# A fused two-layer block on one NeuronCore: the recurrence, router and shared-expert stage with a new order on every engine

## The edit

The arithmetic stays the same but for two details: the exponentials of the router are taken once, over all tiles, behind the loop (in it ACT only subtracts the maximum, with Identity), and the first column of `eku` is a constant 1, which makes the small copy at L948 needless. The rest is order, and who issues what:

- the two weights for keys and values and three rows of parameters are loaded first on ACT's queue, as contiguous rows that TensorE turns; ten other small loads move to SP (`small_in`, 10 times 16) and are waited for in step 2. TensorE turns only two of four weights before the loop;
- the loads of the experts are issued by SP two per step, behind the stores of the step, which move from ACT's queue to SP's;
- in a step every engine handles keys of tile k-1 before the exponentials of tile k; DVE finds the top four of tile k-4 before it normalises tile k-3 and before scan and reciprocal; GpSimd does the inverse root of the router's tile first;
- the shared chunks start one step earlier (step 4), `shared_down` starts in step 6 and is finished before the tables; a dummy activation asks for the Silu table right before the chunks, and one for the exponential's right behind them;
- `over` and `near` are computed by DVE in three instructions before the counts; before, GpSimd made them in four behind its shared products;
- the sums for the expert shares (`comb_sums`) move from before stage B into its first two rounds; the second gather buffer `xgT[1]` moves from the region of the shared weights to that of `h1T`.

```diff
 def shared_chunks(k):
-    return [4 * ((k - 5) // 2) + 2 * ((k - 5) % 2) + x for x in range(2)] if 5 <= k < 5 + T else []
+    return [4 * ((k - 4) // 2) + 2 * ((k - 4) % 2) + x for x in range(2)] if 4 <= k < 4 + T else []
...
         def _(sp):
+            sp.dma_start(bias_bc[:, KB_, :], k_b.partition_broadcast(P), allow_slow_non_contiguous=True)\
+              .then_inc(sem("wnat_in"), 16)
...
-            for c in range(C):
-                up_load(c, range(0, 48, 16), "moe_in")
...
+            for k in range(1, T + 3):
+                n = k - 1
+                if n < T:
+                    sp.wait_ge(sem("vaS"), n + 1)
+                    sp.dma_start(va_dram[n].rearrange("p (h d) -> p h d", h=H), vaS[n % 2]).then_inc(sem(f"kva_out{n % 2}"), 16)
...
+                if k <= 6:
+                    up_load((k - 1) // 3, (16 * ((k - 1) % 3),), "moe_in")
...
         def _(pool):
+            for k in range(T + 4):
+                n = k - 3
+                if 0 <= n < T:
+                    inv_sqrt(rstd[:, n % 2:n % 2 + 1], mv[:, n % 2, 1:2], LN_EPS, "mvB", n + 1, "rstdB")
+                n = k - 1
+                if 0 <= n < T:
+                    key_rms(n)
+                n = k - 4
+                if 0 <= n < T:
+                    pick_masks(n)
...
         def _(act):
+            def table_for(function):
+                at = next(spare)
+                act.activation(small[:, at:at + 1], mhalf[:, 0:1], function)
...
                 if 0 <= n < T:
                     act.wait_ge(sem("biased"), n + 1)
-                    act.activation(pexp[:, n, :], bank[5][:, 0:E], ACT.Exp, bias=nmx[n % 2]).then_inc(sem("pexp"), 1)
+                    act.activation(pexp[:, n, :], bank[5][:, 0:E], ACT.Identity, bias=nmx[n % 2]).then_inc(sem("pexp"), 1)
...
+                if 4 <= k < T:
+                    table_for(ACT.Silu)
                 for x in shared_chunks(k):
                     shared_out(x)
+                if 4 <= k < T - 1:
+                    table_for(ACT.Exp)
+
+            act.wait_ge(sem("pexp"), T)
+            act.activation(pexp, pexp, ACT.Exp).then_inc(sem("pexp"), 1)
+            table_for(ACT.Silu)
...
         def _(dve):
+            dve.wait_ge(sem("routing"), T)
+            ranks = rank_all[:, :, :]
+            chain(dve.scalar_tensor_tensor(near, ranks, float(S), idx_all[:, :, :], ALU.is_lt, ALU.mult), "r")
+            dve.tensor_scalar(over, ranks, float(S), float(S), ALU.is_ge, ALU.mult)
+            chain(dve.scalar_tensor_tensor(near, near, float(S), ranks, ALU.mult, ALU.add), "r")
             dve.wait_ge(sem("counts"), 1)
...
-                if n == 0:
-                    comb_sums(3)
+                if n < 2:
+                    comb_sums(2 * n)
+                    comb_sums(2 * n + 1)
+                if n == 1:
                     comb_shares()
...
         def _(pe):
+            for k in range(1, T + 1):
+                chunks = shared_chunks(k)
+                key_value(k - 1)
+                if k >= 3:
+                    hidden_turn(k - 3)
                 if k < T:
+                    row_turns(k)
+                if k >= 3:
+                    router(k - 3)
+                key_turn(k - 1)
+                if k >= 4:
+                    rank(k - 4)
+                for x in chunks[:1]:
+                    shared_up(x)
+                if k >= 6:
+                    shared_down(k - 6)
+                if k >= 2:
+                    mix_turn(k - 2)
+                for x in chunks[1:]:
+                    shared_up(x)
```

521 lines of the change are left out of this document (271 added, 250 removed).

## What the kernel has to compute

```python
x = x + tanh(g_xattn[0]) * wkv(time_decay, time_first, layernorm(x), ctx)   # recurrence over the 128 tokens
x = x + tanh(g_ffn[0])   * moe(layernorm(x), router, wg, wu, wd, swg, swu, swd)
x = x + tanh(g_xattn[1]) * cross_attention(layernorm(x), ctx, ...)
x = x + tanh(g_ffn[1])   * mx_ffn(layernorm(x), gate_w, up_w, down_w)

def wkv step:  y_t = (e1 * aa + e2 * v_t) / (e1 * bb + e2);  aa, bb, pp = decayed sums of e^k * v and e^k
def moe(x):    logits = x @ router_w; top 4 of 64 by logits + bias; shares = softmax of those four
               routed = sum over the four of share * (silu(x @ wg[e]) * (x @ wu[e])) @ wd[e]
               shared = sum over 2 of (silu(x @ swg) * (x @ swu)) @ swd
```

## The kernel as it stood

| | us |
|---|---|
| median of three executions | 488.26 |
| the profiled execution, device time | 490.75 |
| its span from first to last instruction | 489.0 |
| stage A until `tok_u` | 140.5 |
| stage B (first turned block to last product) | 149.1 to 272 |
| stages C and D | 272 to 489 |
| mean granted clock of TensorE | 0.944 of full speed |
| busy: PE, DVE, POOL, ACT | 399.0, 338.3, 247.7, 183.9 |

### One profiled run, no edit

One profiled execution on the slowest core, in us unless ns is written; L12 is line 12 of the kernel. 1 busy time (PEld: TensorE's weight loads), 2 busy tenths in 40 slices (PEclk: granted clock), 3 DMA queues, 4 the chain that ended last, 5 costly groups with the idle time before them and its releaser, 6 DMA issues.

```text
span 489.0 us, 8460 instructions
## 1 busy us (share of the span) xinstructions
PE 399.0 (82%) x2839; PEld 285.7 (58%) x2839; DVE 338.3 (69%) x786; ACT 183.9 (38%) x416; POOL 247.7 (51%) x353
## 2 busy tenths in 40 slices
PE   0566777778699899999859878699878999988875
PEld 0354666666577566777646756576655455555544
DVE  0578967654587455688737258678664999999991
ACT  0354466444503455545334623235444122212210
POOL 2357655523437887666602477854212454455441
PEclk9999889878979999999989998889997999999997
DMA  7999991110853997769964253333100000000000
GB/s 209 277 221 278 249 290 55 54 54 12 172 109 96 247 292 210 202 200 189 148 164 136 90 159 111 118 107 112 44 2 1 0 11 1 11 11 12 11 11 23
DMA packets 72313, 57.41 MB, mean 117 GB/s; under 512 B 38864, under 2 KB 64592, under 8 KB 72272
## 3 DMA queue, kind: packets, MB, share of 16 engines
q1 hardware_dynamic: 60880, 37.23, 28.6%
q0 software_dynamic: 4608, 12.59, 11.7%
q10 hardware_dynamic: 6784, 7.05, 4.3%
HBM read 42.18 MB, written 14.68 MB: 116 GB/s over the span
## 4 chain that ended last, share of the span: by engine, by line
PE 30%; issue 19%; POOL 18%; DVE 13%; DMA 7%; SPq 7%; ACTq 3%; ACT 2%; POOLq 0%; DVEq 0%
PE psum L1239 5%; SPq L408 5%; POOL shared L565 3%; POOL arena_dn L651 3%; DMA ys_dram<-stage 3%; POOL arena_up L589 3%; POOL mx_w L654 3%; DMA bias_bc<-_xattn_norm_k_img_w_dram 2%; PE psum L1423 2%; PE psum L1249 2%; PE psum L1426 2%; PE psum L1396 2%; PE psum L1495 2%; PE psum L1254 2%; PE psum L1405 2%
## 5 line engine op out<-in xcount | busy, mean ns | idle before, releaser
L565 POOL DMA_INDIRECT shared<-h_dram,tok_u x64 | 64.3, 1005 | 33.0 <-issue 14.5
L1526 PE MATMUL psum<-arena_dn 128*128 128x512 f32 x128 | 57.1, 598 | 3.2 <-ACT arena_dn L808 3.2
L651 POOL TENSOR_TENSOR arena_dn<-arena_dn 128x512 f32<-128x512 f32 x16 | 20.3, 1270 | 45.7 <-DVE arena_dn L1072 45.7
L1526 PEld LDWEIGHTS psum<-arena_dn 128*128 128x128 f32 x128 | 23.7, 190 | 31.3 <-issue 26.3
L589 POOL DMA_INDIRECT arena_up<-ys_dram,slot_u x32 | 31.4, 982 | 10.6 <-issue 10.6
L1239 PE MATMUL psum<-ident,arena_dn 128*128 128x128 f32 x96 | 17.8, 305 | 22.5 <-DVE arena_dn L901 19.3
L1239 PE MATMUL psum<-ident,arena_up 128*128 128x128 f32 x144 | 25.7, 295 | 12.0 <-DVE arena_up L1194 2.5
L1103 DVE TENSOR_TENSOR h1T<-psum,h1T 128x128 f32<-128x128 f32 x32 | 9.3, 291 | 33.6 <-ACT h1T L756 33.3
L1239 PE MATMUL psum<-ident,mx_w 128*128 128x128 f32 x128 | 22.3, 303 | 11.7 <-POOL mx_w L654 8.8
L1621 PE MATMUL psum<-arena_dn,mx_w 128*128 128x256 f32 x128 | 31.2, 401 | 0.4 <-ACT mx_w L818 0.3
L1239 PEld LDWEIGHTS psum<-ident,arena_up 128*128 128x128 f32 x144 | 17.5, 149 | 20.3 <-DVE arena_up L1194 4.9
(11 more groups left out here) (231 smaller groups left out, 1029.4 us busy)
## 6 DMA issues: line engine op xcount, KB each, us to landing
ys_dram<-stage SPq DMA_DIRECT2D x32, 256.0 KB, 3.7
arena_up<-in_L_ffn_wg_dram SPq DMA_DIRECT2D x8, 512.0 KB, 8.3
arena_up<-in_L_ffn_wu_dram SPq DMA_DIRECT2D x8, 512.0 KB, 7.3
arena_dn<-in_L_ffn_wd_dram SPq DMA_DIRECT2D x64, 64.0 KB
arena_dn<-in_L_ffn_wd_dram SPq DMA_DIRECT2D x3, 1024.0 KB, 11.2
va_dram<-stage ACTq DMA_DIRECT2D x8, 256.0 KB, 3.5
kT_dram<-stage ACTq DMA_DIRECT2D x8, 256.0 KB, 3.6
arena_up<-kT_dram SPq DMA_DIRECT2D x8, 256.0 KB, 2.7
```

What stands on the lines that cost most here:

```text
L565: pool.indirect_dma_start(out=xg[n % 4][:, b, :], out_offset=None, in_=h1_dram[:, :], in_offset=bass.IndirectOffsetOnAxis(ap=tok_u[:, 2 * ...
L651: pool.tensor_tensor(haF[h], haF[h], heF[h], ALU.subtract).then_inc(sem("hint"), 1)
L1526: ins = pe.matmul(bank[2 * part + h][:, :], xTF[n % 2][:, c, :], mx_gu[:, c, lo:lo + HW], start=(c == 0), stop=(c == C - 1))
```

## Forecast, written ahead of the run

No engine was full in stage A: TensorE started late and idled about 2 us per loop turn, and stage B followed the token table. Terms of -28.2 plus 3.3 for clock gave -24.9: 465.9 profiled, 464 us median, range 453 to 475.

## Measured

The edit saved 3.5% of the run time.

The changed kernel took 470.64 us in the median of four executions (468.89 to 472.56) against 488.86 (483.58 to 492.06): a ratio of 0.965, interval 0.960 to 0.970, or 18.2 us less (a ratio leaves out executions over 1.5% above the fastest of the same kernel, a median takes in all). I had forecast 464 with 453 to 475. Its profiled execution has a span of 469.6 us (489.0 before), so the profiles differ by 19.4 where I had worked out 24.9.

A forecast was written before the change was run, and what follows sets the result against it.

The forecast's parts named there:

- Start: Program start to first key product: the product starts at 12.0 us in place of 25.4, -13.4 us.
- rival 2: Start held by transfers: weights and parameter rows land late, first key product at 17; +6 to +8, 471 us; chance 0.11.
- Steps 1 to 3: First pipeline steps: new order ties them together, 22.7 us where they took 17.9, +4.8 us.
- Steps 4 to 8: Later pipeline steps: 8.9, 8.9, 10, 10 and 9.5 us, 47.3 against 59.5, -12.2 us.
- Rival 1: Pipeline steps stay longer, 11 us in place of 9.5: +7.5 us, 471 us; chance 0.12.
- To the counts: Behind the loop up to the counts: 15.5 us against 18.7, with 1.3 of waits for masks, -3.2 us.
- Counts to table: From the counts to the token table's cast: 14.9 us against 19.1, -4.2 us.
- Clock: Windows from 43 to 140 us: a third of the 10 us loss stays, +3.3 us (0 to 10).
- Rival 5: Slower: clock stays at 1.2 GHz in the dense part from step 6 to the tables; all gives about 505; chance 0.04.
- rival 6: ScalarE's table loads also drain the engine, so it needs 10.6 us in steps 4 to 6: +5, 469 us; chance 0.02.
- Behind the table: Stage B, token table to end: as long as before, 348.5 us, counted as no change.
- Rival 4: Gain given back in stage B, no change within 2%, if expert weights come late: 479 to 490 us; chance 0.06.

The follow-up runs named there:

- the runs with the new order of the steps: Changed kernel with `shared_down` before router product and key turn, ScalarE and GpSimd reordered: 466.45 us; plus masks first and fillings: 462.83; plus early identity products: 460.47.
- the run with the maximum first: Changed kernel, but ScalarE subtracts the router's maximum ahead of the squares and copies `h1T` right behind them: median 472.6 us.
- the old loads: Changed kernel with first loads issued as before the change: small loads and four weights on ScalarE's queue, key product behind the 13th: 482.75 us.
- the early start: Changed kernel with new step order, last masks first and filling products, plus TensorE multiplying the identity from 2.57 us on: 460.47 us, ratio 0.942.

## Review

### Why the prediction was right, and where it was not

- **Start, right.** -12.75 against -13.4, and one to one to the table. The weights were there when the first row turn ended, at 9.93; rival 2 fell.
- **Steps 1 to 3, right** (+5.05 against +4.8): the new order does tie the steps together there, and I had added up the chain.
- **Steps 4 to 8: the failed term.** I took VectorE's work (8.4 to 9.1, "I take 8.9") for steps 4 and 5, and TensorE's work plus 0.75 for the others. At full clock they took 10.54, 9.70, 10.33, 10.67 and 10.66, 51.9 in place of 47.3: +4.6. I had worked out the round trip of the keys for steps 1 to 3 and dropped it for the later steps, where the table load and the Silu lie in it too. The loads were to lie "where ACT waited anyway". Silu's does so in steps 6 to 8; in steps 4 and 5, without `shared_down`, TensorE waits for what stands behind it, 0.82 us each. Rival 1, to which I gave 0.12, was the case for 4.6 of its 7.5 us.
- **To the counts: the other mis-sized term.** 19.2 in place of 15.5, with 4.35 us of waits for 1.3; the other 0.65 is TensorE's own work (14.86 busy for the 14.2 that I had added up). The 1.8 us of waits due to GpSimd's order are shown. The 1.25 for `h1` fell to 0.99 in the runs with the new order of the steps, and the wait for Silu was 0.75 or more in every run: these are not taken apart.
- **Counts to table, right in size** (-4.5 against -4.2), but of what `near` brings only 0.3 us is shown, and that at the lower clock. With `near` back on GpSimd 2.39 of VectorE's 4.56 us of waiting returned; the other 3.2 us of the gain are not `near`'s.
- **Clock, right in size** (3.0 against 3.3) **by luck**: stretches at 1.2 GHz remained in steps 2, 4 and 8, but the third of 10 us was a choice, and the run with the maximum first, with the same work, had none in steps 4 and 8 and paid 1.0 behind the counts. Rival 5 fell: the dense part held 1.00 from 90 to 109 us.
- **Table load: rival 6 fell.** The next activation starts 1.30 us after the load's start also where the load is in the path, and ScalarE was busy for 7.72 us in a step of 9.70. The Trainium skill (ScalarE: Activation LUTs, What ACT_TABLE_LOAD costs) adds a drain of 1.38 us to each switch. By an estimate from that figure ScalarE's work would be 10.5 us, more than the steps of 9.2 us in the run with `shared_down` first. No run here shows the drain.
- **Behind the table, right**: 342.4 to 348.5 us in all profiles, where the kernel before has the 348.5. Rival 4 fell: the experts' weights held nothing up, and early in stage B TensorE waits for gathers as before (one took 9.16 us to land).

Together: +0.65 for the start, +4.6, +3.7, the small terms -0.8, and -2.7 of scatter behind the table make the 5.5 us between forecast and profile. The two mis-sized terms err the same way, by 8.3 us; the forecast holds because its range was 22 us wide, and the scatter behind the table helped by 2.7.

The signs that I had set say the same. The first key product, the end of the idle 2 us and of VectorE's wait for GpSimd, and the distance from table to end came out as told. The counts came at 109.22 (97 to 101 expected) and the table at 123.79 (112 to 116), and steps 4 and 8 took over 11 us (11.38 and 12.34), which I had called a sign of being wrong; at full clock none did. One reading of mine was off without touching the sum: in the kernel before, steps take 12.2 to 13.9 us from step 6 on; steps 4 and 5 took 21.0 together.

### What to carry to other kernels

When a software pipeline is re-ordered, follow one tile's round trip through all engines for each kind of step and compare it with each engine's busy time: the longer of the two is the step, and removing one wait inside it only moves the idle time to the next. A round trip is filled by work that does not depend on it, placed between its start and its return; here 1.73 us of it per step, with the other engines' order fitted to it, gave 4.1 us in three steps, where two re-orderings of the engine waited for gave nothing. An engine's queue behind the loop deserves the same look as the loop: two products ahead of two short masks cost 1.8 us. And before a difference of a microsecond is put down to an edit, look at the granted clock of the stretch in both profiles: with `near` on GpSimd 1.0 of 1.3 us went with it.

### What the hardware did that I had not expected

**TensorE begins slowly while the granted clock says 1.00.** In all thirteen profiles of the changed kernel and its variants the first eight weight turns took 1.91 or 1.92 us; eight such turns in step 2 took 1.04. The first ones stood at about 10 us, but at 20.10 with the old loads, so the slow start does not end at a fixed time; TensorE's row there:

```profile
20.10 1.92 PE L1291 MATMUL psum<-ident,mx_w 128*128 128x128 f32 x8
```

In eight of the twelve without the early start the slow stretch reached into step 1 (four passes of the key product 1.91 in place of 1.03), which then took 7.8 or 7.9 us, in place of 5.7 where nothing was filled in. The Trainium skill (TensorE: Matmul & The Clock Gate, What's actually happening) says that the lower level, 1.2 GHz, is where an idle engine begins, and that from run to run a different number of first matmuls falls into it. By the durations the trace agrees in both, though the granted clock does not show it. Only in the run with the earliest products did it: its first window was granted 0.87, all of the loss behind 9 us.

```profile
0.00:12.51 12.51, 8.14 (x39) 7.52 (x39) 3.69 (x12) 3.30 (x9) 5.63 (x32) 0.87 0.86 260
```

First rows of the changed kernel run again, for comparison with 12.62 above:

```profile
12.54 1.22 PE L1348 MATMUL psum<-bias_bc,arena_dn 128*128 128x256 f32 x2 [0.78 <-DVE attn_w L931]
13.55 1.91 PE L1350 MATMUL psum<-attn_w,arena_dn 128*128 128x256 f32 x4
```

**The same gaps do not always bring the clock down.** Steps 4 and 8 of the changed kernel were granted 0.85 and 0.86 in both its profiles; the run with `near` on GpSimd, which does not differ from it up to there, had 1.00 in both steps and lost its share behind the counts. A stretch at 1.2 GHz cost 0 to 1.7 us, by what else was waited for and by which products it fell on. In step 8 it followed waits of only 1.08 and 0.33 us; why it came in some executions and not in others stays open.

**A wait named in the profile can hide a second one.** `h1T` was named, and the subtraction 0.1 us before the product's start was the one that ended last.
